# A graph attention layer on one core: segment sums as fp32 products weighted by ScalarE, and one tail tile per block

## The diff under test

The comparison writes 0 where the target is equal and 1 where it isn't. ScalarE therefore turns the transposed matrix back with 1 - x when it copies it, and makes the weighted matrix itself, one instruction a tile: exp(score - max - 2^100 * hot), an fp32 tile of 128 x 128 that is zero off the target. TensorE sums with that tile as the stationary operand and the gathered x with its ones (65 columns, fp32) as the moving one, for block `prev` in place of `before`. VectorE's multiplication, both subtractions and ScalarE's six splitting copies are gone. The numbers 0 to 127 of the comparison lie in PSUM, in the bank of the row scan, and the first row scan writes back to PSUM, where the second reads it. There is one tail tile in place of two. The gather of a block now waits for the sums of the block four before it (`summed`), not for its multiplication (`weighted`), and the row scan stands ahead of the comparison in VectorE's order.

```diff
-TAIL = 2
+TAIL = 1
-        a_sum = ps_acc[:, 0:SUMS]
+        a_sum = ps_acc[:, 0:D + 1]
+        row_iota = ps_row[:, ROW:ROW + P // 2].bitcast(BF16)
+        weight = sb("weight", [P, TILES, P])
...
         # GpSimd, gather
-                    pool.wait_ge(weighted[0], b.n - (BUFS - 1))
+                    pool.wait_ge(summed[0], b.n - (BUFS - 1))
...
         # ScalarE
-                act.activation(hotT[b.two][:, a:z, :], ps, ACT.Copy).then_inc(hot_sb[p], 1)
+                act.activation(hotT[b.two][:, a:z, :], ps, ACT.Copy, bias=1.0, scale=-1.0).then_inc(hot_sb[p], 1)
-            def weigh(b):
-                act.wait_ge(arg_done, b.n + 1)
-                act.activation(weight[:, :], arg[:, :], ACT.Exp).then_inc(weights_done, 1)
-            def split(b, k, p):
...
-                act.activation(parts[:, a:z, k, :], rows[:, a:z, :], ACT.Copy).then_inc(part_set[k][p], 1)
+            def weigh(b, p):
+                if p == 0:
+                    act.wait_ge(arg_done, b.n + 1)
+                if follows(b, 1):
+                    act.wait_ge(summed[p], b.n)
+                for g in range(*piece(p)):
+                    last = act.activation(weight[:, g, :], hot[b.four][:, g, :], ACT.Exp,
+                                          bias=arg[:, g:g + 1], scale=-MASKED)
+                last.then_inc(weights_done[p], 1)
...
         # TensorE, sum_edges
-                    last = pe.matmul(a_sum, hot[b.four][:, g, :], triple[:, g, 0:SUMS],
+                    last = pe.matmul(a_sum, weight[:, g, :], got[b.four][:, g, D:2 * D + 1],
                                      start=(g == 0), stop=(g == TILES - 1))
...
         # TensorE, step
-                if exists(before):
-                    for p in range(NP):
-                        sum_edges(before, p)
                 if exists(nxt):
-                    for p in range(NP):
-                        transpose_hot(nxt, p)
+                    transpose_hot(nxt, 0)
+                    transpose_hot(nxt, 1)
+                if exists(prev):
+                    sum_edges(prev, 0)
                 if exists(before):
                     transpose_sum_prod(before)
+                if exists(prev):
+                    sum_edges(prev, 1)
+                if exists(nxt):
+                    transpose_hot(nxt, 2)
+                if exists(prev):
+                    sum_edges(prev, 2)
...
         # VectorE
-                    iota_h[:, :].rearrange("p (z n a) -> p z n a", z=1, a=2).to_broadcast([P, z - a, P // 2, 2]),
+                    row_iota.rearrange("p (z n a) -> p z n a", z=1, a=2).to_broadcast([P, z - a, P // 2, 2]),
                     dst_rel[:, a:z, :].rearrange("p g (z a) -> p g z a", z=1).to_broadcast([P, z - a, P // 2, 2]),
-                    ALU.is_equal).then_inc(hot_built[c], 1)
+                    ALU.not_equal).then_inc(hot_built[c], 1)
...
-                chain("row", dve.tensor_tensor_scan(row_max[:, :], row_gap[:, 0:ROW], ps_row[0:1, 0:ROW], LOWEST,
+                chain("row", dve.tensor_tensor_scan(ps_row[0:1, 0:ROW], row_gap[:, 0:ROW], ps_row[0:1, 0:ROW], LOWEST,
                                                     ALU.add, ALU.max), b)
-                dve.tensor_tensor_scan(row_max[:, ROW - 1::-1], row_gap[:, ROW:0:-1], row_max[:, ROW - 1::-1], LOWEST,
+                dve.tensor_tensor_scan(row_max[:, ROW - 1::-1], row_gap[:, ROW:0:-1], ps_row[0:1, ROW - 1::-1], LOWEST,
                                        ALU.add, ALU.max).then_inc(row_done, 1)
...
-            def weight_rows(b, p):
...
-            def rest(b, k, p):
...
-                    chain("sum", dve.tensor_reduce(sums[:, :], a_sum.rearrange("p (s d) -> p d s", s=3), AX.X, ALU.add), b)
+                chain("sum", dve.tensor_copy(sums[:, :], a_sum), b)
```

More of the change, by code:

```diff
@@ L198, in gnn_layer @@
         mean_var = sb("mean_var", [P, 2])
-        spare = triple[:, :, :].rearrange("p g d -> p (g d)")
-        rows_i = spare[:, 0:2 * SEARCH_ROW].bitcast(I32)
+        spare = weight[:, :, :].rearrange("p g n -> p (g n)")
+        rows_i = spare[:, 0:SEARCH_ROW].bitcast(I32)
         below = hotT[1][:, :, :].rearrange("p g n -> p (g n)")[:, 0:SEARCH_ROW]
@@ L215, in part @@
             taken[0] += width
-            return spare[0:LANES, 2 * (taken[0] - width):2 * taken[0]].bitcast(dt)
+            view = spare[0:LANES, taken[0] - width:taken[0]]
+            return view if dt is F32 else view.bitcast(dt)
         g_src, g_dst, g_to = part(1, I32), part(1, I32), part(1, I32)
@@ L247, in gnn_layer @@
         gap_set = sem("gap_set")
+        iota_ps = sem("iota_ps")
+        numbers_set = sem("numbers_set")
         watt_in = sem("watt_in")
@@ L290, in gnn_layer @@
         arg_done = sem("arg_done")
[L291 to L296, removed]
+        weights_done = by_piece("weights_done")
+        summed = by_piece("summed")
         h_neigh_done = sem("h_neigh_done")
@@ L315, in gnn_layer @@
         g_wide, g_wide_ps = runs_done, rows_ps
-        g_args, g_exps = arg_done, weights_done
-        g_sent_done, g_sums_ps, g_new_done = row_done, back_ps, weighted[0]
+        g_args, g_exps = arg_done, weights_done[0]
+        g_sent_done, g_sums_ps, g_new_done = row_done, back_ps, hot_ps[0]
         g_own = own["rel"]
@@ L712, in step @@
                 if exists(prev):
-                    weigh(prev)
+                    weigh(prev, 0)
                 if exists(b):
@@ L717, in step @@
                     copy_hot(nxt, 1)
-                    copy_hot(nxt, 2)
                 if exists(prev):
-                    for p in range(NP):
-                        split(prev, 0, p)
+                    weigh(prev, 1)
                 if exists(b):
                     tanh(b, 3)
+                if exists(before):
+                    copy_sum_prod(before)
                 if exists(prev):
-                    for p in range(NP):
-                        split(prev, 1, p)
+                    weigh(prev, 2)
+                if exists(nxt):
+                    copy_hot(nxt, 2)
                 if exists(b):
@@ L862, in sum_edges @@
             def sum_edges(b, p):
-                if p == 0 and follows(b, 1):
-                    pe.wait_ge(own["z1"], b.n)
-                pe.wait_ge(parts_done[p], b.n + 1)
+                if p == 0:
+                    if follows(b, 1):
+                        pe.wait_ge(own["sum"], b.n)
+                    if follows(b, 2):
+                        pe.wait_ge(own["z1"], b.n - 1)
+                pe.wait_ge(weights_done[p], b.n + 1)
                 for g in range(*piece(p)):
-                    last = pe.matmul(a_sum, hot[b.four][:, g, :], triple[:, g, 0:SUMS],
+                    last = pe.matmul(a_sum, weight[:, g, :], got[b.four][:, g, D:2 * D + 1],
                                      start=(g == 0), stop=(g == TILES - 1))
-                if p == NP - 1:
-                    last.then_inc(summed, 1)
+                last.then_inc(summed[p], 1)
             def transpose_sum_prod(b):
@@ L885, in _ @@
             pe.wait_ge(w_sb, 2)
+            pe.wait_ge(numbers_set, 1)
+            pe.transpose(row_iota, numbers, ident16[:, :]).then_inc(iota_ps, 1)
             def step(third, before, prev, b, nxt, ahead):
@@ L916, in general_block @@
             def general_block(b, k, i):
-                pe.matmul(a_sum[:, 0:D + 1], ident[:, :], state_piece[k][:, bass.ds(i, 1), 0:D + 1].rearrange("p a d -> p (a d)"),
-                          start=True, stop=True).then_inc(summed, 1)
+                pe.matmul(a_sum, ident[:, :], state_piece[k][:, bass.ds(i, 1), 0:D + 1].rearrange("p a d -> p (a d)"),
+                          start=True, stop=True).then_inc(summed[NP - 1], 1)
                 transpose_sum_prod(b)
@@ L965, in _ @@
                 .then_inc(falls_ready, 1)
-            dve.wait_ge(consts, 7)
-            dve.tensor_copy(ident16[:, :], ident[:, :])
-            link(dve.tensor_copy(iota_h[:, :], iota_i[:, :]))
+            dve.wait_ge(consts, 6)
+            link(dve.tensor_copy(ident16[:, :], ident[:, :]))
             BOUNDS = BLOCKS + 1
@@ L1045, in _ @@
                 dve.memset(got[k][:, :, 2 * D:2 * D + 1], 1.0).then_inc(ones_set, 1)
+            link(dve.tensor_scalar(den[:, :], bound[:, :], 1.0 / P, None, ALU.mult))
+            dve.tensor_scalar(numbers, ident[:, :], 0.0, den[:, 0:1], ALU.mult, ALU.add).then_inc(numbers_set, 1)
+            dve.wait_ge(iota_ps, 1)
             dve.memset(gap[:, :], 0.0).then_inc(gap_set, 1)
@@ L1136, in set_gaps, with neighbours @@
                                                ALU.subtract), b)
-            def weight_rows(b, p):
[L1140 to L1145, removed]
-            def rest(b, k, p):
[L1149 to L1161, removed]
-                    chain("sum", dve.tensor_reduce(sums[:, :], a_sum.rearrange("p (s d) -> p d s", s=3), AX.X, ALU.add), b)
-                else:
-                    chain("sum", dve.tensor_copy(sums[:, :], a_sum[:, 0:D + 1]), b)
```

(10 more changed lines are left out.)

35 lines of the change are left out of this document (11 added, 24 removed).

## The program it belongs to

```python
h = x @ Watt.T + Watt_b
e = sum(h[dst] * tanh(h[src] + edge_attr), axis=-1, keepdims=True) / 8
e = leaky_relu(e)                                    # slope 0.2
m = segment_max(e, dst)
p = exp(e - m[dst])
alpha = p / (segment_sum(p, dst)[dst] + 1e-9)
n = segment_sum(x[src] * alpha, dst)
y = leaky_relu((x + n) @ W1.T + b1 + (x * n) @ W2.T + b2)
out = layernorm(x + y)
```

## Where the time went without the edit

| what | value |
|---|---|
| time, median of 3 | 2434.07 us (2429.45 to 2435.82) |
| profiled execution, its own time | 2435.8 us |
| its span | 2434.1 us |
| POOL busy | 1824.6 us (75%), of it the gathers L560: 1794.0 us, 1716 of 1045 ns on the mean |
| DVE busy | 1799.4 us (74%) |
| PE busy, PEld busy | 1051.8 us (43%), 905.3 us (37%) |
| ACT busy | 875.6 us (36%) |
| DMA, mean | 79 GB/s |
| granted TensorE clock, mean | 0.60 of full speed |
| chain that ended last | POOL gathers L560 67%, issue 22%, POOL's sequencer 7% |
| DVE edge addition L1084 waiting for gathers | 293.8 us |
| 19 products of a block's sums, L869 | 3.21 us |

### Its profile

The page is one execution under the profiler, slowest core; times in us unless marked ns, Lnnn a source line. Parts: engine busy times, 40 slices in busy tenths (PEclk is TensorE's granted clock), DMA queues, the critical chain, the costliest instruction groups (busy, mean ns, idle before and its releaser), DMA issues.

```text
span 2434.1 us, 41241 instructions
## 1 busy us (share of the span) xinstructions
PE 1051.8 (43%) x10542; PEld 905.3 (37%) x10542; DVE 1799.4 (74%) x8215; ACT 875.6 (36%) x2120; POOL 1824.6 (75%) x1741
## 2 busy tenths in 40 slices
PE   3334444444434444454444454444344444444441
PEld 3334333334433333343333343343343333433331
DVE  5577778678777778687687787787777776877866
ACT  4343333334243333333344243343333333343431
POOL 2777777777777777777777777777777777777773
PEclk8565556655565565556565566566555655666555
DMA  7323323232322323233232332323323232323322
GB/s 193 88 74 78 80 71 81 69 82 70 81 78 71 82 70 82 70 82 80 72 81 70 82 80 70 81 69 81 81 70 81 69 81 70 79 72 79 81 60 55
DMA packets 243239, 191.45 MB, mean 79 GB/s; under 512 B 190278, under 2 KB 202876, under 8 KB 243100
## 3 DMA queue, kind: packets, MB, share of 16 engines
q0 software_dynamic: 55072, 113.24, 17.4%
q1 hardware_dynamic: 188028, 76.98, 13.6%
HBM read 180.47 MB, written 9.60 MB: 78 GB/s over the span
## 4 chain that ended last, share of the span: by engine, by line
POOL 68%; issue 22%; POOLq 7%; SPq 1%; DMA 1%; DVE 1%; PE 0%; ACT 0%; DVEq 0%; ACTq 0%
POOL got L560 67%; POOLq L570 4%; POOLq L550 2%; SPq L422 1%; DMA triple<-in_dst 1%; POOL hx L374 0%; POOLq L567 0%; PE ps_acc L869 0%; POOLq L88 0%; POOL hx L376 0%; POOL hx L524 0%; POOLq L557 0%; DMA got<-table,src_i 0%; POOLq L337 0%; DMA dst_i<-in_dst 0%
## 5 line engine op out<-in xcount | busy, mean ns | idle before, releaser
L560 POOL DMA_INDIRECT got<-table,src_i x1716 | 1794.0, 1045 | 550.3 <-issue 550.3
L662 ACT ACTIVATE edge<-edge 128x256 f32<-128x256 f32 (+1 forms) x490 | 198.2, 404 | 1072.8 <-DVE edge L1084 1063.7
L1084 DVE TENSOR_TENSOR edge<-edge,got 128x256 f32<-128x256 f32 (+1 forms) x490 | 199.3, 407 | 297.2 <-DMA got<-table,src_i 293.8
L876 PE MATMUL ps_misc<-ident,sum_prod 128*128 128x128 f32 x98 | 46.5, 474 | 727.5 <-DVE sum_prod L1172 727.5
L657 ACT ACTIVATE hotT<-ps_hot 128x1024 bf16<-128x1024 bf16 (+1 forms) x294 | 236.6, 841 | 343.6 <-PE ps_hot L817 343.6
L831 PEld LDWEIGHTS ps_hd<-h,hotT 128*128 128x128 bf16 x5586 | 340.4, 134 | 19.5 <-issue 4.9
L831 PE MATMUL ps_hd<-h,hotT 128*128 (+1 forms) x5586 | 338.1, 242 | 4.5 <-DVE raw L1095 4.5
L1095 DVE CUSTOM_DVE_ANT_0 edge<-edge,ps_hd 128x64 f32<-128x64 f32 x1862 | 298.7, 211 | 1.4 <-PE ps_hd L831 0.4
L876 PEld LDWEIGHTS ps_misc<-ident,sum_prod 128*128 128x128 f32 x98 | 17.9, 182 | 747.0 <-DVE sum_prod L1172 747.0
L869 PE MATMUL ps_acc<-triple,hot 128*128 128x195 bf16 x1862 | 295.3, 347 | 0.3 <-DVE z L1178 0.3
L694 ACT ACTIVATE triple<-rows 128x520 bf16<-128x520 f32 (+1 forms) x588 | 284.5, 550 | 14.9 <-DVE rows L1152 11.8
(11 more groups left out here) (122 smaller groups left out, 1418.6 us busy)
## 6 DMA issues: line engine op xcount, KB each, us to landing
edge<-in_edge_attr SPq DMA_DIRECT2D x98, 544.0 KB
got<-table,src_i POOLq DMA_INDIRECT x1716, 2.5
edge<-in_edge_attr SPq DMA_DIRECT2D x98, 64.0 KB
table<-hx SPq DMA_DIRECT2D x12, 512.0 KB
row_i<-in_dst SPq DMA_DIRECT2D x196, 1.0 KB
got<-in_x SPq DMA_DIRECT2D x3, 768.0 KB, 14.4
src_i<-in_src SPq DMA_DIRECT2D x98, 8.5 KB
src_i<-in_src SPq DMA_DIRECT2D x98, 1.0 KB
```

Source lines behind the costliest of these rows:

```text
L560: pool.indirect_dma_start(got[b.four][:, g, 0:2 * D], None, table, bass.IndirectOffsetOnAxis(ap=src_i[b.four][:, g:g + 1], axis=0))\
L662: act.activation(edge[b.two][:, a:z, :], edge[b.two][:, a:z, :], ACT.Tanh).then_inc(tanh_done[c], 1)
L1084: dve.tensor_tensor(edge[b.two][:, a:z, :], edge[b.two][:, a:z, :], got[b.four][:, a:z, 0:D], ALU.add).then_inc(added[c], 1)
```

## Timing with the edit

Change in run time: -6.8%.

The kernel after takes 2266.67 us (median, 2264.81 to 2267.17), the kernel before beside it 2434.95 us: a ratio of 0.9318, 95% interval 0.9306 to 0.9330, 168 us less. The forecast was 2305 us, range 2262 to 2375.

What follows compares the result with a forecast made beforehand. GpSimd's gathers were taken as the bound: 57 us before the first, 2143 for 1716 gathers with pauses, 45 of stretching and about 57 after the last sum to 2302 us; predicted 2305 us, range 2262 to 2375.

Steps and rivals of the forecast that it cites:

- the sum: Whole kernel: 57 us before the first gather, 2143 of gathers, 45 of stretching, about 57 after the last: 2302 us.
- What bounded the kernel: GpSimd's gather stream: 1716 gathers with constant 0.30 us pauses never wait for another engine; 173 us are stretched gathers.
- What stretched them: Gathers beginning during VectorE instructions with two SBUF operands: 1.84 us inside the second row scan, 0.94 inside the PSUM-reading first.
- The term that was mis-sized: Stretch left by edge additions (0.42 us, five per block), row gaps and small operations: about 45 of 173 us.
- The tail: Number of gathers: hardly changes, as a block of about 2176 edges needs 17 tiles or 18 either way.
- The other side: TensorE's fp32 sums: 18 pairs cost at most 12.4 us against 3.2 for the 19 bf16 ones, within a ring.
- The 21 us: Estimated ring per block with overlapped weight loads: row scan, exponents, ScalarE's 18 exponentials, sums, next block's row transposes.
- the pairs of products didn't overlap: Strongest way to slower, in TensorE's sums: ring about 25 us a block, 2565 us in all; slower was given 0.09.

## Afterwards

### Why the prediction was right

The forecast was faster by 5%, 2305 us in a range of 2262 to 2375; measured were 2266.67 us, 7% less than before, inside the range, 5 us above its lower end. The mechanism was right; one term of the sum was far too large.

**What bounded the kernel.** The step was that GpSimd's 1716 gathers run back to back and alone set the pace, with 173 us of them being stretch, that is their time above the median of 944 ns each. It held. After the change the gathers have the same count, median and pause (1715, 944 ns, 0.30 us), and their busy time fell from 1794.0 to 1625.6 us: 168 us, and the measured time fell by 168 us. This is the main cause of the outcome: gathers hardly wait for VectorE any more. Step by step, the single tail tile alone gave 60 us, the operands in PSUM with the row scan's new place another 43, and the rest, with the multiplication and the split gone, 61.

**What stretched them.** The step was that VectorE instructions with two inputs in SBUF hold a gather up, and that one input in PSUM is enough to avoid that. It held in both directions. With the second row scan reading SBUF again the kernel took 2303.6 us, with the comparison's numbers in SBUF again 2283.7, both with instructions of unchanged length. Three additions of 128x512 put into VectorE's step took the kernel to 2306.4 us with both inputs in SBUF and to 2282.7 us with one in PSUM. So it isn't VectorE's load. The Trainium skill, page SBUF — State Buffer, section Who interferes with whom, has the rule: a VectorE instruction with two SBUF inputs contends with a GpSimd instruction that reads SBUF, and the later one waits until the earlier ends. The trace agrees, if a gather counts as such an instruction (its indices lie in SBUF): one that began 0.23 us into the 0.94 us scan, with the scan reading SBUF again, took 1.47 us instead of 0.94 and ended 0.76 us after the scan. One reading of the step was too simple. The gather of 1.84 us in the kernel before, put down to the second scan, ended 1.14 us after it and 0.82 us after the edge addition directly behind it, which held it on. Of the 62 us of stretch at the second scans 26 are such waits. With one input in PSUM the scan no longer holds the gather up to that point, and the change's new order, which the step did not name, puts an instruction with one input behind the scan.

**The term that was mis-sized.** The sum had 45 us of stretch left, for the edge additions, the row gaps and small instructions; 6.6 us were left. With it the sum would have been 57 + 2143 + 7 + 57 = 2264 us, and the span was 2263.1. The 45 came without a working; the step counted instructions by their kind, and a short one that stands alone costs almost nothing. A gather that meets a two-input addition ends 0.82 us after that one's end and takes 0.94 us undisturbed, so it loses what is left of the addition less 0.13 us. The loss therefore grows faster than the square of the length: the same 1536 columns of additions a block cost 12 us of stretch in six pieces of 418 ns, 36 us in three of 684 ns, 115 us in one of 1752 ns. The edge additions are of the shortest kind (0.4 us, 490 of them) and cost 5 us in the kernel after. In the kernel before they cost about 30: 4 where a gather began in one, and the 26 behind the second scans, which went with the scans' hold and the new order. So the stretch of the kernel before could not be shared out by instructions as if each held a gather by itself.

**The tail.** The step looked at the single tail tile only for the number of gathers, which would stay. The number stayed, but the tail alone took the kernel from 2431 to 2371 us. 26 of these 60 us are the second scan's length: with one tail tile and that scan padded to its old 512 elements the kernel took 2397.6 us. Where the other 34 lie is not shown. The sum didn't suffer, because the 173 us of stretch, of which it left 45, hold the tail's share too. The single tail tile is also what leaves room for the numbers: with 384 columns the row leaves a quarter of its PSUM bank free, with 512 none.

**The other side.** The step was that the fp32 sums close a ring of row scan, exponents, exponentials and sums of about 21 us a block, just under the gathers, and that it would pass them if the pairs of products didn't overlap. The 21 us came without a working, but the ring is there and of that size: without nearly half of the gathers (963 for 1715) the kernel still took 2244.0 us, 21.7 us a block, with the sums 30% of the chain. Three blocks of four took 20 to 21 us; nearly every fourth took 25 to 26, because VectorE stands still for 4.1 to 5.0 us at the loop's jump back, 22 times, which the step did not have. It did not pass because the products do overlap: 16 of them take 3.51 us, 0.44 a pair, and not the 0.69 us of a pair alone, so 18 pairs cost 7.9 us and not 12.4; 4.5 us more would have made the ring longer than the gathers' 21.9 us a block. But the margin was thin: the three additions with one input in PSUM, 1.9 us of VectorE a block, stretched the gathers by 6 us more than in the kernel after and cost 16, with GpSimd down to 15% of the chain.

### What to carry to other kernels

Where GpSimd's gathers are the bound, look at what VectorE runs while one begins, not at how busy VectorE is: a long instruction with two SBUF inputs costs a gather nearly its remaining length, and more if another such instruction stands directly behind it, so move one input to PSUM, hand the work to other engines (here ScalarE and TensorE), or cut the instruction up, the longest first. Price the loss by what is left of the instruction when the gather begins, less the 0.13 to 0.19 us seen here; the square of the length overprices the short ones. Price what is moved to other engines against the next limit: here the ring of the other engines, 21.7 us a block, lies just under the gathers' 21.9, and cutting the gathers by nearly half gave 23 us. About 1 us of the ring's 21.7 is VectorE's stand at the loop's jump (4.6 us in four blocks), so longer turns would be the next thing to try, together with fewer gathers; no run here shows it. What could be had at once lay behind the loop: the norm on VectorE alone, in a wait of the drain, took the kernel to 2245.5 us, 0.9% below the kernel after by the times and 1.4% by the ratios to the kernel before beside each (0.9189 / 0.9318).

### What the runs showed of the hardware that was not expected

- The hold works the other way as well. Beside GpSimd's operations of 5.2 us, which read two SBUF tensors, VectorE's product of 128x256 took 5.25 us, and 0.42 us with GpSimd idle.
- A gather that has waited for one VectorE instruction is not always next: in the kernel before 67 of the 97 that the second scan stretched waited on through the edge addition directly behind it, 0.38 us more each.
- A row scan on a single partition (384 elements, 0.94 us) holds a gather as an instruction on 128 partitions does: 32 us of stretch by 98 of them.
- Copies from SBUF to SBUF with one input (1024 columns in 0.63 us, twice the rate of the additions) stretch a gather as well, but by 0.09 us on the mean (12.5 us over 147 gathers), and not until their end. The Trainium skill, page SBUF — State Buffer, section Who interferes with whom, states that in a two-port mode the other engine waits for the whole instruction. If the copies ran in such a mode, which their doubled rate suggests and no run shows, the measurement shows less for these gathers.
- TensorE's granted clock fell from 0.60 to 0.51 of full speed although its busy share rose from 43% to 65%; the row of the granted clock reads 5 tenths in every slice but the first, the lower level of 1.2 GHz.
- At the jump back of a loop with four blocks a turn VectorE stood still for 4.0 to 5.3 us, 22 times, 100 us in the kernel after.
